# Output sums of a recurrent scan: states as the stationary operand, and down products spread over a tile's first round

## The edit

The output sums no longer pass through GpSimd. After each step, TensorE takes the state itself as stationary operand, and as moving operand r (or k), laid out by head in `rbd`: 8 columns to a token, of which each holds one head's rows and zeros elsewhere. One step has 4 matmuls of 32 columns; the result stands by state column in partitions and by head in columns. ScalarE writes `rbd` (8 masked copies for r, 8 for k, in each round), and copies each 4 steps' results to `ys`, from which 12 small stores to DRAM follow. The tail takes kept outputs by head: the share of the starts comes from 32x32 blocks and 256 moving columns, and y is copied by ScalarE. The down products of a tile's experts stand at other steps, from step 3 on.

```diff
-              "down": (8, 8, 9, 9, 9, 9, 10, 10, 10, 10, 12, 12, 12, 12, 13, 13)}
+              "down": (3, 3, 5, 5, 7, 7, 9, 9, 10, 10, 11, 11, 12, 12, 13, 13)}
     # "weights" of EXPERTS_AT: (1, 6, 15, ...) becomes (1, 8, 15, ...)
-Y_AT = ({14: (0, 12), 15: (0, 8), 16: (0, 4), 18: (0, 8), 19: (1, 6), 21: (1, 12), 23: (1, 14)}, ...)
+READOUTS_AT = {0: (-1,), 2: (-2, -1), 3: (-1,)}
 # GpSimd
-            def readout_products(r, q, part):
-                m, kind = divmod(part, KINDS)
-                base = m * ZH + q * SS
...
-                i = gp.tensor_tensor(v(zr, base + (kind - 1) * ZK, (STEPS, OWN), (OT, N), (1, STEPS)),
-                                     states(STEPS * q, m * HW + (kind - 1) * OWN * N, OWN, STEPS),
-                                     v(r_t[r % 2], m * OT + q * SS, (STEPS, OWN), (0, N), (1, STEPS)), ALU.mult)
 # TensorE
-            def readout(r, pair, rows):
-                for i_ in rows:
-                    i = mm(v(ps_f, m * KINDS * OT + pair * 2 * SS, (OT, KINDS), (1, 2 * SS)),
-                           c_("spread", N - 1 - row, (1, P)),
-                           v(zr, m * ZH + row * OT + pair * 2 * SS, (ZK, KINDS), (1, 2 * SS)), row == 0, row == N - 1)
+            def readout(g):
+                r, j = divmod(g, J)
+                q, i_ = divmod(j, STEPS)
+                if j == 0:
+                    pe.wait_ge(s_rbd, r + 1)
+                    pe.wait_ge(s_kbd, r + 1)
+                if i_ == 0:
+                    need(pe, s_ys, QUARTERS * r + q)
+                for kind, step, n in ((0, g, P), (1, g - 1, FIRST * N)):
+                    for m in range(HALVES):
+                        i = mm(v(ps_f, kind * OWN * NY + (i_ * HALVES + m) * HH, (NY, OWN), (1, HH), n=n),
+                               v(ring, step % RING * SW + m * HW + kind * 2 * OWN * N, (1, n)),
+                               v(rbd, (r % 2 * 2 + kind) * BD + (m * OT + q * SS + i_) * HH, (STEPS * HH, OWN), (1, HH)))
+                if i_ == STEPS - 1:
                     i.then_inc(s_y, 1)
 # ScalarE
+            def outputs(b):                      # at every fourth step
+                act.wait_ge(s_y, b + 1)
+                need(act, s_k_y[b % 2], 16 * KINDS * OWN * (b // 2))
+                at = b % 2 * 2 * OWN * NY
+                sc.copy(v(ys, at, (1, OWN * NY)), v(ps_f, 0, (1, OWN * NY)))
+                sc.copy(v(ys, at + OWN * NY, (1, OWN * NY), n=FIRST * N),
+                        v(ps_f, OWN * NY, (1, OWN * NY), n=FIRST * N)).then_inc(s_ys, 1)
+            def by_head(p, kind, rows, done):    # at step 7 for r, at step 14 for k
+                for h in range(HH):
+                    i = sc.activation(v(rbd, (2 * p + kind) * BD + h, (HH, HALVES * OT)), rows, ACT.Identity,
+                                      scale=c_("headones", h * N, (1, 1)))
+                i.then_inc(done, 1)
 # stores, 12 for every four steps
+            def keep_y(b):
+                sp.wait_ge(s_ys, b + 1)
+                for s in range(OWN):
+                    for row, kind, p0 in ((2 * s, 0, s), (2 * s + 1, 0, OWN + s), (2 * OWN + s, 1, s)):
+                        sp.dma_start(bass.AP(kept_y.tensor, row * N * SEG * H + b * NY, [[SEG * H, N], [1, NY]]),
+                                     v(ys, ((b % 2 * 2 + kind) * OWN + s) * NY, (1, NY), p0=p0 * N, n=N)).then_inc(s_k_y[b % 2], 16)
 # the tail, TensorE
-            def share_of_start(c):
-                for m in range(HALVES):
-                    for o in range(OWN):
-                        tokens = (OT, rounds_of), (OWN * STEPS, QUARTERS), (1, STEPS)
-                        i = mm(v(part_banks[c][0], m * ET + o * STEPS, *tokens),
-                               v(start_bd, (o * HALVES + m) * P, (1, P)),
-                               v(k_rows, m * OWNED + c * ET + o * STEPS, *tokens))
+            def outputs_of(c):
+                for m in range(HALVES):
+                    for o in range(2):
+                        for pair in range(HH // 2):
+                            i = mm(v(part_banks[c][0], m * ET, (1, ET), p0=2 * N * pair, n=2 * N),
+                                   v(start_h, ((m * 4 + pair) * 2 + o) * 2 * N, (1, 2 * N), p0=2 * N * c, n=2 * N),
+                                   v(k_y, m * HH + 2 * pair + o, (H, SEG), p0=2 * N * c, n=2 * N), o == 0, o == 1)
```

More of the change, by code:

```diff
@@ L134 @@
 NCONST = _at
-END_WO, END_MEAN, NEND = 0, 2 * C, 2 * C + P
+END_WO, END_MEAN, END_ROWS, END_UNIT, NEND = 0, 2 * C, 2 * C + P, 2 * C + P + 2 * N, 2 * C + P + 3 * N
 class Part:
@@ L154, in v, with build @@
     return bass.AP(a.tensor, a.offset + off, [list(a.ap[0])] + [list(d) for d in dims])
-def build(nc, x, params, end_params, down, up, iota_e, vscratch, kept, kept_v, kept_g, out, rounds):
+def build(nc, x, params, end_params, down, up, iota_e, vscratch, kept, kept_y, kept_v, kept_g, out, rounds):
     tiles = rounds // 2
@@ L236, in build @@
         ring = sb("ring", RING * SW)
-        ZK = N * OT
-        ZH = KINDS * ZK
-        zr = sb("zr", HALVES * ZH)
+        BD = HALVES * OT * HH
+        NY = STEPS * H
+        rbd = sb("rbd", 2 * 2 * BD)
+        ys = sb("ys", 2 * 2 * OWN * NY)
         VQ = HALVES * N * SS
@@ L320, in build @@
         NM = OWN - 1
[L321 to L324, removed]
+        SEG = OWNED // OWN
+        k_prod = Part(rbd, 0, SEG * H)
+        maps = sb("maps", 2 * HALVES * NM * P)
+        start_h = sb("start_h", HALVES * 4 * 2 * 2 * N)
         map_t = Part(xf, 0, HALVES * NM * P)
@@ L338, in build @@
         yrs_t = [xnt, xxx, rest_a, neg_a]
-        k_bv = Part(wdown, 0, HALVES * OWNED)
-        k_gate = Part(wdown, HALVES * OWNED, HALVES * OWNED)
+        k_y = Part(wdown, 0, SEG * H)
+        k_bv = Part(rbd, 0, HALVES * OWNED)
+        k_gate = Part(rbd, HALVES * OWNED, HALVES * OWNED)
         o_x, o_g = ([Part(t, at + (2 * i + k) * 2 * C, 2 * C) for t, at in ((wdown, 2 * HALVES * OWNED), (wup, 0))
@@ L397, in build @@
         s_state = sem("s_state")
-        s_z = [sem(f"s_z{m}") for m in range(HALVES)]
+        s_rbd = sem("s_rbd")
+        s_kbd = sem("s_kbd")
         s_y = sem("s_y")
-        s_yr = sem("s_yr")
-        s_k_y = sem("s_k_y")
+        s_ys = sem("s_ys")
+        s_k_y = [sem(f"s_k_y{i}") for i in range(2)]
         s_k_gate = sem("s_k_gate")
@@ L442, in build @@
         s_e_sbd = sem("s_e_sbd")
+        s_e_shp = sem("s_e_shp")
+        s_e_shz = sem("s_e_shz")
+        s_e_sh = sem("s_e_sh")
         s_e_ky = sem("s_e_ky")
@@ L540, in round_of_x, with seg_x @@
                 return bass.AP(x.tensor, n * TOK * 2 * C, [[2 * C, TOK], [1, 2 * C]])
+            def seg_x(c, u):
+                return bass.AP(x.tensor, (u * P * SEGS + (FIRST + c) * STEPS) * 2 * C,
+                               [[QT * 2 * C, P // STEPS], [2 * C, STEPS], [1, C]])
             def own_x(tile, count):
@@ L573, in load_kept, with load_y, part_rows @@
                                      [[HALVES * OWNED, P], [1, HALVES * OWNED]])).then_inc(done, 16)
-            def part_rows(dram, c):
-                return bass.AP(dram.tensor, c * ET * C, [[C, P], [P * C, 2], [1, C]])
+            def keep_y(b):
[4 more added lines that the diff above has]
+                                     v(ys, ((b % 2 * 2 + kind) * OWN + s) * NY, (1, NY), p0=p0 * N, n=N)).then_inc(s_k_y[b % 2], 16)
+            def load_y(dst, row, n, done):
+                sp.dma_start(v(dst, 0, (1, SEG * H), n=n),
+                             bass.AP(kept_y.tensor, row * SEG * H, [[SEG * H, n], [1, SEG * H]])).then_inc(done, 16)
+            def part_rows(dram, c, u):
+                return bass.AP(dram.tensor, (u * P * OWN + c * STEPS) * C, [[SS * C, P // STEPS], [C, STEPS], [1, C]])
             def end_loads():
@@ L586, in end_loads @@
                                              [[QT * C, P // STEPS], [C, STEPS], [1, C]])).then_inc(s_e_kp, 16)
[L588 to L591, removed]
+                for i in range(2):
+                    sp.wait_ge(s_k_y[i], 16 * KINDS * OWN * rounds * QUARTERS // 2)
+                load_y(k_prod, P, FIRST * N, s_e_kp)
                 sp.wait_ge(s_h, 8 * tiles)
+                load_y(k_y, 0, P, s_e_ky)
                 sp.dma_start(v(ew, 0, (1, NEND)), end_params).then_inc(s_k_par, 16)
+                sp.wait_ge(s_e_prp, FIRST)
                 sp.wait_ge(s_k_bv, 16 * rounds)
-                load_kept(k_bv, 2, s_e_kb)
+                load_kept(k_bv, 0, s_e_kb)
                 sp.wait_ge(s_k_gate, 16 * rounds)
-                load_kept(k_gate, 3, s_e_kg)
+                load_kept(k_gate, 1, s_e_kg)
             def keep_silu(u):
@@ L608, in part_x @@
                 for u in range(2):
-                    sp.dma_start(v(o_x[c], u * C, (1, C)), own_x(2 * c + u, 2 * QUARTERS)).then_inc(s_e_x[c], 16)
+                    sp.dma_start(v(o_x[c], u * C, (1, C)), seg_x(c, u)).then_inc(s_e_x[c], 16)
             def part_silu(c):
-                sp.wait_ge(s_k_g, 16 * 2 * (c + 1))
```

(144 more changed lines are left out.)

36 lines of the change are left out of this document (5 added, 31 removed).

## The program it belongs to

```python
# xn = layernorm(x); result = x + attn(xn) * silu(ffn(xn)); C = 256, 16 heads of N = 16
def step(S, inp):                       # S: 16x16 per head
    r_, w_, k_, v_, kk_, b_ = inp
    sab = einsum('bhvk,bhk->bhv', S, kk_)
    S = S * exp(w_)[:, :, None, :] + sab[..., None] * b_[:, :, None, :] + v_[..., None] * k_[:, :, None, :]
    y = einsum('bhvk,bhk->bhv', S, r_)  # the output sums
    return (S, y)
_, y = lax.scan(step, S0, ...)          # then norm by head, bonus, gate, output projection
# ffn: 8 heads, product keys, top 10 of 4096 experts
h = einsum('bsd,bshkd->bshk', x, w_down[idx]); h = gelu(h) * softmax(vals)
out = einsum('bshk,bshkd->bsd', h, w_up[idx])
```

## Baseline

| | before |
|---|---|
| median time, 3 runs | 1380.7 us (1378.52 to 1391.13) |
| profiled execution | 1375.27 us; span of its slowest core 1373.5 us |
| busy: TensorE, VectorE, GpSimd, ScalarE | 1144.7, 1136.6, 913.0, 330.1 us |
| chain that ended last | DVE 40%, PE 39%, issue 8%, POOL 6%, ACT 5% |
| 473 to 636 us (163 us): PE, DVE, ACT, POOL busy | 146.67, 147.55, 42.83, 123.04 us |
| products for the output sums on GpSimd | L711 215.0 us, L707 139.3 us |
| granted TensorE clock, mean over the span | 0.858 of full on the profiled core, 0.895 on the quickest |
| scan; tail | to 1248 us; 1248 to 1373.5 us |

### Its profile

How to read it: one execution, slowest core, us unless ns; L and a number is a source line. 1 busy time by engine, 2 the same in 40 slices (tenths; PEclk the granted TensorE clock), 3 DMA queues, 4 the chain that set the end, 5 groups by cost and what they waited for, 6 DMA issues and landing times.

```text
span 1373.5 us, 23471 instructions; the slowest of 8 cores (1349.2 to 1373.5 us)
## 1 busy us (share of the span) xinstructions
PE 1144.7 (83%) x8198; PEld 939.0 (68%) x8198; DVE 1136.6 (83%) x3578; ACT 330.1 (24%) x853; POOL 913.0 (66%) x1164
## 2 busy tenths in 40 slices
PE   2666869788878998899979988799979988887987
PEld 2444648676767777687767777687767776766875
DVE  3288789899998998889978998889988998885425
ACT  0421312313050314222230404231231305101013
POOL 0267887778776877678767877678776877774000
PEclk9565969999997999879987999879996999779987
DMA  9201010101010101001010101001010101000161
GB/s 300 91 14 35 16 51 5 34 19 41 22 37 19 41 22 30 26 3 48 14 36 19 41 23 33 23 8 51 12 31 19 38 15 37 11 7 5 40 222 35
DMA packets 81430, 53.96 MB, mean 39 GB/s; under 512 B 53408, under 2 KB 78112, under 8 KB 80288
## 3 DMA queue, kind: packets, MB, share of 16 engines
q1 hardware_dynamic: 81312, 52.47, 13.2%
HBM read 41.97 MB, written 10.49 MB: 38 GB/s over the span
## 4 chain that ended last, share of the span: by engine, by line
DVE 40%; PE 39%; issue 8%; POOL 6%; ACT 5%; DMA 1%; SPq 1%; DVEq 0%; POOLq 0%; ACTq 0%
PE ps_h L1557 11%; PE ps_a L1557 9%; PE ps_u L1557 8%; PE ps_f L1557 8%; DVE t_kk L1516 5%; DVE ring L1533 5%; DVE ps_u L1522 4%; POOL zr L711 2%; DVE scores L1182 2%; PE ps_s L1557 2%; ACT gh L922 2%; DVE scores L1127 1%; POOL t_dvk L736 1%; DVE sel L1191 1%; DVE gh L1277 1%
## 5 line engine op out<-in xcount | busy, mean ns | idle before, releaser
L736 POOL TENSOR_TENSOR t_dvk<-ring,decay 128x384 f32<-128x384 f32 x256 | 228.8, 894 | 228.8 <-DVE ring L1533 228.8
L1557 PE MATMUL ps_u<-t_kk,cst 128*128 128x384 f32 x512 | 263.4, 601 | 129.6 <-DVE t_kk L1516 128.7
L1557 PEld LDWEIGHTS ps_f<-zr,cst 128*128 128x128 f32 x2048 | 274.8, 213 | 20.8 <-issue 8.0
L1557 PE MATMUL ps_f<-zr,cst 128*128 128x96 f32 x2048 | 277.3, 297 | 0.0
L711 POOL TENSOR_TENSOR zr<-ring,r_t 128x256 f32<-128x256 f32 x256 | 215.0, 855 | 0.0
L1557 PEld LDWEIGHTS ps_u<-t_kk,cst 128*128 128x128 f32 x512 | 89.4, 215 | 172.0 <-DVE t_kk L1516 167.7
L1522 DVE TENSOR_TENSOR ps_u<-ps_u,behind 128x384 f32<-128x384 f32 x256 | 142.1, 555 | 76.2 <-PE ps_u L1557 75.2
L1557 PE MATMUL ps_h<-xh,wdown 128*128 128x128 f32 x1024 | 153.4, 312 | 33.0 <-ACT gh L922 32.7
L742 POOL TENSOR_TENSOR t_dvk<-t_dvk,vk 128x128 f32<-128x128 f32 x256 | 162.8, 636 | 24.2
L1557 PEld LDWEIGHTS ps_h<-xh,wdown 128*128 128x128 f32 x1024 | 142.2, 221 | 50.9 <-ACT gh L922 47.3
L1557 PE MATMUL ps_h<-wup,gh 128*128 128x256 f32 x512 | 138.8, 423 | 6.7 <-DVE gh L1277 6.7
(11 more groups left out here) (264 smaller groups left out, 1676.5 us busy)
## 6 DMA issues: line engine op xcount, KB each, us to landing
vk<-v_scratch SPq DMA_DIRECT2D x128, 128.0 KB
x_in<-in_x SPq DMA_DIRECT2D x16, 256.0 KB, 2.8
wdown<-in_down SPq DMA_DIRECT2D x1, 4096.0 KB, 25.4
wup<-in_up SPq DMA_DIRECT2D x1, 4096.0 KB, 36.7
zr<-kept SPq DMA_DIRECT2D x3, 1024.0 KB, 7.4
cst<-in_params SPq DMA_DIRECT2D x1, 2651.5 KB, 12.0
kept_v<-xxx SPq DMA_DIRECT2D x16, 128.0 KB, 1.9
kept<-yr SPq DMA_DIRECT2D x32, 64.0 KB, 2.0
```

Source lines behind the costliest of these rows:

```text
L736: gp.tensor_tensor(v(t_dvk, 0, *STATE), state_after(j - 1), of_step(decay[turn.par], j), ALU.mult).then_inc(s_pd, 1)
L1557: return te.matmul(o, lhs, rhs, start=first, stop=last)
```

## Timing with the edit

New time over old: 1.0404, so slower.

The kernel after takes 1439.7 us (median of 4 runs, 1433.06 to 1440.25), the kernel before 1385.9 us beside it (1378.52 to 1391.53): ratio 1.0404, 95% interval 1.0341 to 1.0466. It is 4% slower; 1335 us was forecast. Medians here are of all runs of a kernel, while ratios and their intervals leave out executions in which one half of the chip showed a lower clock and took longer, so the two can differ a little. The profiled execution took 1440.25 us, with a span of 1438.4 us on its slowest core.

A forecast was written before the change was run, and what follows sets the result against it. VectorE was taken to set the scan's pace. From 1380.7 us, less 15 for contention with GpSimd, less 35 of regained idle, plus 4 in the tail, came 1335 us, range 1300 to 1368.

The forecast's parts named there:

- Idle regained on VectorE: 35 us of 86: In the scan, VectorE regains 35 of 86 us idle, as GpSimd's step work and the step's matmul no longer stand behind others.
- steps in which GpSimd comes late with the decayed state: In the scan, said to take part of VectorE's 86 us idle, besides 76.2 us waiting over the run for the step's matmul.
- The price of a piece: On TensorE's readouts, the stationary load sets 112 to 114 ns each; narrower loads save 3 us of about 16 a round.
- VectorE's relief: Over all VectorE's f16 operations, less contention with GpSimd, which loses a third of its work, gives back 15 us.
- The tail: After the scan, 14.6 us of readout bursts and 18 us of waiting go, start states and spreading cost more: 4 us worse.
- The start states' share: In the tail, 64 matmuls of 256 columns in two passes take 27 us in place of 7.
- The strongest way to slower: ScalarE's 110 us of copies and masks delay activations, 768 stores enter v's queue; with the tail's 20 us, 1400; slower 0.07.

## Looking back

### Why the prediction was wrong

The forecast was 1335 us and the kernel took 1439.7, where the kernel before takes 1385.9. The main cause of the outcome is TensorE's clock. The new readouts move 32 columns for each stationary load where the old ones moved 96, and the granted clock of the slowest core fell from 0.858 to 0.749. Cutting the old readouts to 32 columns, with nothing else changed, made the kernel before slower by 4.8% (1449.3 against 1379.9 us) at a clock of 0.77; letting the new readouts move 80 columns on average, with pieces, waits and result the same, brought 1389.6 us at a clock of 0.85.

- **"Idle regained on VectorE: 35 us of 86" is the step that failed.** VectorE was to wait less for the matmul in each step of the scan, as bursts of readouts vanish, and less for GpSimd, which the change relieves. The step took every TensorE duration from rows of before and so held the clock still. At half clock eight readout pieces take 1.47 us and at full clock 0.88 us, and the step's matmul is slowed with them, 302.7 us over the run where it took 263.4. VectorE's wait for it rose from 76.2 to 181.7 us; less the 62 us of work that VectorE saved, that is most of the 61 us by which the scan grew, where it was forecast some 50 us shorter. The bursts did count: with the four readouts of each four steps put back into one burst, the new kernel took 1571.5 us, 132 us more.
- **The other reason for that gain, "steps in which GpSimd comes late with the decayed state", had nothing to give.** The operation that takes GpSimd's decayed state finds VectorE idle for 3.0 us over the whole run of the kernel before:

```profile
L1533 DVE TENSOR_TENSOR ring<-ps_u,t_dvk 128x384 f32<-128x384 f32 x256 | 139.2, 544 | 3.0 <-issue 0.5
```

  So GpSimd was not late in the scan. What its relief gave VectorE there was quicker operations.
- **The price of a piece was right, the saving on it wrong.** I said that the stationary load sets it, 112 to 114 ns. Two timeline rows of the kernel after (start us, us, engine, what), the first at half and the second at full clock:

```profile
500.30 1.47 PE L1560 MATMUL ps_f<-rbd,ring 128*128 128x32 f32 x8
...
520.70 0.88 PE L1560 MATMUL ps_f<-rbd,ring 128*128 128x32 f32 x8
```

  That is 110 ns at full clock, so 128 pieces a round take 14.1 us, against 14.6 in the old form; 3 us off "about 16" a round were forecast for the narrower half of the loads and didn't come. Cutting the readout matmuls to 5 in 16, with about the same columns, ended at 1329.3 us, 110 us lower, at a clock of 0.79 to 0.82: the number of pieces counts, though part of this gain is the higher clock.
- **VectorE's relief was real and too small in my sum.** I gave 15 us to contention with GpSimd. VectorE's busy time fell by 62 us, 1136.6 to 1074.5. The largest f16 comparison (min/median/max ns) after:

```profile
L1258 DVE TENSOR_TENSOR oh_a<-iota_e,hi_t x64: 1208/1215/1537, 219.5 to 1352.9; 80x2048 f16<-80x2048 f16 x64
```

  Its median was 1537 ns, and it stayed at 1535 where only the down products were moved and GpSimd kept its products. The GPSIMD Engine Reference of the Trainium skill ("Specifications") has GpSimd share its SBUF interfaces with VectorE, and the trace agrees for this operation. The f32 operation that writes the state didn't change (median 543 and 546 ns), and the relief was more than used up by VectorE's longer wait for TensorE.
- **The tail came out as forecast in sum, not in its terms.** 4 us more were expected and 1 us measured (126.3 against 125.4 us). The start states' share, priced at 27 us from the time of a piece that has the array to itself, took 9.7 us, 1392.5 to 1402.2 us, for 128 pieces (7.4 us before, for 64 columns a piece): 76 ns each, where two pieces of 512 columns in 0.86 us make an estimated 0.21 us for one of 256. They lie on different 32-column strips and run together (each lasts 604 ns at the median, while they start 76 ns apart on average), as the Trainium skill says of tiles (TensorEngine Tiling (Array Packing), "Key Properties"). The way from the last state to the products' transposes shortened by only 4 us (60.7 to 56.3), not by 18, because there the experts' chain between VectorE, ScalarE and TensorE took the readouts' place. That two misses nearly cancelled was luck.
- **The strongest way to slower had a wrong mechanism.** It was ScalarE's copies and masks and the stores. ScalarE did grow by 119 us (330.1 to 448.8), more than the 110 forecast, but TensorE's down products wait less for it, not more (32.7 us before, 8.6 after, and 28.6 with the down products put back to their old steps), and the kernel with 5 of 16 readout matmuls kept all of that work and beat the kernel before by 3.5%.
- **The moved down products had no term of their own.** Alone on the kernel before they bring 1351.6 against 1380.2 us (ratio 0.9813, interval 0.9718 to 0.9908). Putting them back in the kernel after costs 109 us (1549.0). The two parts don't add: the new readouts alone are +12.2%, the moved down products alone -1.9%, both together +4.0%.

What stays open: with the readouts widened and the clock back at 0.85 the kernel still stands at 1389.6 us, no quicker than the kernel before and 38 us over the one with the new down steps alone at 0.886. So the narrow columns explain 50 us, and not why the change brings no gain without them. The rest of the clock, the unchanged number of pieces, and 40 us of idle weight load ahead of the readouts ("issue", 8 us before) are candidates; they weren't parted. Nor is it shown why the new readouts at the old down steps (1549.0 us) are 100 us slower than the old readouts of 32 columns at the same steps (1449.3 us).

### What to carry to other kernels

Before narrowing a moving operand, ask what TensorE's clock does: where the stationary load already sets a piece's time, fewer columns save nothing (110 against 114 ns here) and may cost the clock for everything else, 4.8% here. Read the granted clock by stretch, before and after, and take no TensorE duration over into a forecast without it; a TensorE that is 95% busy can be at half clock. Count pieces rather than columns when small matmuls are to be made cheaper. Before pricing the relief of an engine, look up how long the others wait for it (3.0 us here). And run each part of a two-part change alone, since a good schedule (-1.9%) can hide much of a bad form (+12.2%).

### What the runs showed of the hardware that was not expected

- The clock falls after some 2 us of idle TensorE in the stretches shown of both kernels, and stays at half for very different times: 9.6 us on average before, 16 us after, 6.6 us with the better schedule, up to 25 us and more while TensorE is busy nearly throughout.
- With readouts of 32 columns some falls come with no idle time ahead: 5 of 39 after and 15 of 41 with the old readouts cut, with TensorE busy for all but 0.25 us of the 6 us before. With 96 columns (none of 34) and 80 on average (none of 44) there is no such fall, but neither is there with 32 columns and the old down steps (none of 37), the kernel with more time at half clock (791 of 1355 us); so such falls are a part of the loss, not all of it.
- More work made the kernel faster (80 columns in place of 32: 1439.7 to 1389.6 us) and less work made it slower (32 in place of 96: 1379.9 to 1449.3 us).
- Matmuls of 32 by 32 with 256 columns on four column strips went at 76 ns each, by the estimate of 0.21 us above 2.8 times the rate of pieces that have the array alone.
